# Quantised two-precision 3x3 convolution: band sizes 8, 6, 6, 8 and ScalarE's order over the last two bands

### Which function is being tuned?

```python
mask = repeat(block_mean(x, 8) >= 0.05, 8)
x_high = where(mask, x, EPS)
x_low  = where(mask, EPS, x)
y = conv3x3(quant_uint(x_high, 0.02, 8), quant_weight(w_high, 8)) \
  + conv3x3(quant_uint(x_low,  0.04, 4), quant_weight(w_low, 4))
# quant_uint(x, s, bits) = clip(round(x / s), 0, 2**bits - 1) * s
```

### Which lines change?

The row pairs are cut 8, 6, 6, 8 in place of 8, 8, 4, 8. The matmuls of bands 1 and 2 thus have 336 columns each, and the part of an image that goes by four products grows from 12 pairs to 14; the row differences start at pair 14 in place of 16. In ScalarE's order, `low_scaled(n, 3)` is taken apart for all images but the first: the copy of band 2's M1 to the shared tile now stands between the scaling of band 3's two inner banks and that of its two outer banks. The first image has no fast band and keeps its order.

```diff
--- before.py
+++ after.py
@@ -41,7 +41,7 @@
     PLANE = 2 * EVEN
     PAIRS = H // 2
 
-    BAND = ((0, 8), (8, 8), (16, 4), (20, 8))
+    BAND = ((0, 8), (8, 6), (14, 6), (20, 8))
     BANDS = len(BAND)
     N_MAX = 8 * W
     assert N_MAX <= 512 and sum(count for _, count in BAND) == PAIRS
@@ -545,13 +545,19 @@
                 if first_image(n) and band == 0:
                     act.wait_ge(s_ratio, 1)
                 if fast(n, band):
-                    act.wait_ge(s_low_inner, fast_index(n, band) + 1)
-                    scale_banks(first + 2, 2, band).then_inc(s_scaled_inner, 1)
-                    act.wait_ge(s_low, g + 1)
-                    scale_banks(first, 2, band).then_inc(s_scaled, 1)
+                    inner_scaled(n, band)
+                    outer_scaled(n, band)
                 else:
                     act.wait_ge(s_low, g + 1)
                     scale_banks(first, 3, band).then_inc(s_scaled, 1)
+
+            def inner_scaled(n, band):
+                act.wait_ge(s_low_inner, fast_index(n, band) + 1)
+                scale_banks(BANK[band % 2]["M1"], 2, band).then_inc(s_scaled_inner, 1)
+
+            def outer_scaled(n, band):
+                act.wait_ge(s_low, BANDS * n + band + 1)
+                scale_banks(BANK[band % 2]["M0"], 2, band).then_inc(s_scaled, 1)
 
             def shared_tile(n, band):
                 g = BANDS * n + band
@@ -604,8 +610,9 @@
                     quantise("l", 1, 1, 0)
                     low_scaled(n, 2)
                     quantise("l", 1, 1, 1)
-                    low_scaled(n, 3)
+                    inner_scaled(n, 3)
                     shared_tile(n, 2)
+                    outer_scaled(n, 3)
                     shared_tile(n, 3)
                     for q in range(2):
                         quantise("h", 1, 1, q)
```

### What does the profiler show before the change?

One profiled execution on the slowest core, in us unless ns is written; L12 is line 12 of the kernel. 1 busy time (PEld: TensorE's weight loads), 2 busy tenths in 40 slices (PEclk: granted clock), 3 DMA queues, 4 the chain that ended last, 5 costly groups with the idle time before them and its releaser, 6 DMA issues.

```text
span 630.7 us, 10727 instructions
## 1 busy us (share of the span) xinstructions
PE 607.5 (96%) x3564; PEld 341.7 (54%) x3564; DVE 574.6 (91%) x727; ACT 496.6 (79%) x524; POOL 85.7 (14%) x96
## 2 busy tenths in 40 slices
PE   4897899999999999999999999999999999999996
PEld 3554455555555555555555555555555555555553
DVE  6969999999999999999999999999999999999943
ACT  6886887787887788888778788778888877878543
POOL 4311211111101111011011111011101111100000
PEclk9998999999999999999999999999999999999999
DMA  7489999988799888879978878988778997891122
GB/s 279 154 250 249 257 297 275 270 236 256 261 301 291 246 243 243 241 271 298 283 225 244 238 258 283 301 255 244 216 239 275 300 292 230 235 264 74 77 102 103
DMA packets 48010, 152.25 MB, mean 241 GB/s; under 512 B 2688, under 2 KB 30048, under 8 KB 44032
## 3 DMA queue, kind: packets, MB, share of 16 engines
q1 hardware_dynamic: 14400, 103.95, 41.8%
q0 software_dynamic: 33600, 48.17, 37.9%
HBM read 100.73 MB, written 51.38 MB: 241 GB/s over the span
## 4 chain that ended last, share of the span: by engine, by line
PE 89%; DMA 7%; DVE 1%; ACT 1%; issue 1%; POOL 0%; DVEq 0%; SPq 0%; POOLq 0%
PE psum L387 88%; DMA halves<-x 6%; PE psum L371 1%; DMA wraw_l<-w_low 1%; ACT psum L540 0%; DVE middle L771 0%; DVE pooled L684 0%; ACT rounded_l L502 0%; DVE ybuf L778 0%; DVE w_max_l L653 0%; DVEq L68 0%; POOL halves L350 0%; ACT rounded_h L502 0%; ACT wT_h L520 0%; POOL bias L340 0%
## 5 line engine op out<-in xcount | busy, mean ns | idle before, releaser
L540 ACT ACTIVATE psum<-psum,ratio 128x448 f32<-128x448 f32 (+2 forms) x190 | 186.8, 986 | 103.3 <-PE psum L387 102.2
L387 PE MATMUL psum<-planes,wT_l 128*128 128x448 f16 (+1 forms) x792 | 163.0, 355 | 2.9 <-DVE ybuf L778 2.9
L387 PE MATMUL psum<-planes,wT_h 128*128 128x448 f16 (+1 forms) x792 | 163.0, 354 | 0.0
L387 PEld LDWEIGHTS psum<-planes,wT_l 128*128 128x128 f16 x792 | 76.8, 97 | 78.8 <-DVE ybuf L778 4.2
L387 PEld LDWEIGHTS psum<-planes,wT_h 128*128 128x128 f16 x792 | 76.3, 96 | 76.2 <-ACT wT_h L520 0.4
L502 ACT ACTIVATE rounded_l<-xbuf,inv_act_l 128x1568 int16<-128x1568 f32 (+1 forms) x64 | 101.7, 1591 | 4.4 <-DMA xbuf<-x 4.4
L502 ACT ACTIVATE rounded_h<-xbuf,inv_act_h 128x1568 int16<-128x1568 f32 (+1 forms) x64 | 101.8, 1594 | 0.0
L561 ACT ACTIVATE shared<-psum,bias,out_scale_h 128x448 f32<-128x448 f32 (+1 forms) x128 | 86.2, 674 | 13.8 <-PE psum L387 13.5
L778 DVE SCALAR_TENSOR_TENSOR ybuf<-psum,out_scale_h,shared 128x448 f32<-128x448 f32 x132 | 85.4, 677 | 8.6 <-ACT shared L561 5.9
L350 POOL DMA_DIRECT2D halves<-x x30 | 45.5, 1516 | 341.6 <-DMA halves<-x 341.6
L387 PE MATMUL psum<-rowsums,wT_h 128*128 128x448 f16 (+1 forms) x384 | 86.0, 332 | 1.8 <-ACT wT_h L520 1.7
(11 more groups left out here) (69 smaller groups left out, 484.7 us busy)
## 6 DMA issues: line engine op xcount, KB each, us to landing
xbuf<-x SPq DMA_DIRECT2D x31, 1568.0 KB, 8.4
halves<-x POOLq DMA_DIRECT2D x60, 784.0 KB, 10.8
y<-ybuf SPq DMA_DIRECT2D x32, 896.0 KB, 6.9
y<-ybuf SPq DMA_DIRECT2D x32, 672.0 KB, 7.1
xbuf<-x SPq DMA_DIRECT2D x1, 896.0 KB, 7.8
xbuf<-x SPq DMA_DIRECT2D x1, 672.0 KB, 4.9
wraw_l<-w_low SPq DMA_DIRECT2D x1, 576.0 KB, 3.7
wraw_h<-w_high SPq DMA_DIRECT2D x1, 576.0 KB, 6.1
```

Source lines behind the costliest of these rows:

```text
L387: last = nc.tensor.matmul(out, wT[k][:, mat, :], moving(k, p, band, row, dx), start=(k == "l" and j == 0), stop=(j == len(parts) - 1), ski ...
L540: return nc.scalar.activation(banks, banks, ACT.Identity, scale=ratio[:, 0:1])
```

### How fast was the old version?

| | |
|---|---|
| time, median of 3 runs | 629.69 us (629.45 to 631.88) |
| profiled execution | 632.37 us, its span 630.7 us |
| TensorE (PE) busy | 607.5 us, 96% |
| VectorE (DVE) busy | 574.6 us, 91% |
| ScalarE (ACT) busy | 496.6 us, 79% |
| GpSimd (POOL) busy | 85.7 us, 14% |
| mean granted TensorE clock | 0.996 |
| DMA traffic | 152.25 MB, mean 241 GB/s |

### What did the forecast say?

TensorE was taken to bound the steady loop; 0.29 us less per image over thirty images gave 8.7 us less, a little of which VectorE, nearly level, might lose: 621.5 us, range 618.8 to 625.5.

### What happened to the run time?

The edit saved 1.1% of the run time.

The changed kernel takes 624.55 us (median of 8 runs, 620.32 to 626.97), the kernel before beside it 630.79 us (median of 8 runs, 629.38 to 635.69). The ratio is 0.9892, with a 95% interval of 0.9863 to 0.9921: 1.1% faster, 5 to 9 us. The profiled execution took 621.01 us, its span is 619.3 us. Single executions of the kernel before lie several microseconds apart, but none of the 8 of the changed kernel took as long as the fastest of the 8 before.

What follows compares the result with a forecast made beforehand.

Steps and rivals of the forecast that it cites:

- The sum per image: TensorE matmuls of bands 1 and 2: 7.87 us in place of 8.16 us, so 0.29 us less per image.
- thirty images run in this regime: 8.7 us less: TensorE-bound steady loop: the 0.29 us gain per image was counted for thirty images, 8.7 us in all.
- VectorE's new load: VectorE differences and middle operations: about 0.6 us more per image against 0.94 us idle, about 18.28 of 18.33 us.
- What was said of ScalarE's order: ScalarE's shared tile comes sooner by about what is needed, the 0.98 us outer-bank scaling no longer standing before it.
- The way to the other side: VectorE's difference operations run slower, 0.5 us per image above 18.6 us: about 644 us; slower by over 0.5%: chance 0.03.
- ScalarE's later scaling: ScalarE's scaling still comes before band 3's outer products, with roughly half a microsecond to spare.

### Why was the prediction right or wrong?

The prediction was 621.5 us, with a range of 618.8 to 625.5, and faster; the kernel took 624.55 us beside 630.79 us. The direction and the mechanism held, and the measured gain, 6.2 us, is somewhat smaller than the forecast one, 8.2 us below the 629.69 us then on record.

**The main cause** of the gain is that TensorE streams fewer columns. Two more row pairs of each image go by four products (24 matmuls for the two parts) in place of three tiles (30 matmuls), and TensorE, which is busy throughout the loop, sets its pace. The period of an image fell from 18.626 to 18.340 us. With the new bands alone, and ScalarE's old order, it was 18.340 us as well, and the time 0.9875 of that of before; with half of the step (13 pairs in place of 12 or 14) it was 18.487 us. The granted clock was 1.00 in the loop of all these kernels.

**The sum per image was right.** It was 0.29 us, worked out from 193.3 ns for 448 columns and 98.3 ns for 224, with 336 columns read off the line between them at 145.8 ns. The trace of the changed kernel shows 145.7 ns and 0.286 us.

**The number of images that get it was too high.** The step that was mis-sized is "thirty images run in this regime: 8.7 us less". The traces show the full gain over 28 image periods, from the start of image 3 to that of image 31 (the first is image 0): 8.0 us. The two images before that lost some of it. The starts of images 1 and 3 in the changed kernel:

```profile
40.29 0.74 PE L387 MATMUL psum<-rowsums,wT_l 128*128 128x448 f16 x3
...
81.54 0.74 PE L387 MATMUL psum<-rowsums,wT_l 128*128 128x448 f16 x3
```

and in the kernel with the old bands and ScalarE's new order:

```profile
40.82 0.74 PE L387 MATMUL psum<-rowsums,wT_l 128*128 128x448 f16 x3
...
81.62 0.74 PE L387 MATMUL psum<-rowsums,wT_l 128*128 128x448 f16 x3
```

Images 1 and 2 took 41.25 us with the new bands and 40.80 us with the old: 0.45 us more, where two images at 0.286 us should have taken 0.57 us off. With the new bands and the old order of ScalarE they took 41.25 us too, and with 15 pairs by four products 41.63 us. TensorE's waits for VectorE's output rows from 38 to 101 us (us in total, times, longest), changed kernel:

```profile
PE psum L387 <- DVE ybuf L786: 3.9, 4, 2.0
```

and with the old bands and the new order:

```profile
PE psum L387 <- DVE ybuf L786: 3.0, 2, 1.8
```

So TensorE waits there for VectorE, to which the new bands give more to do. That this is the reason for the 0.45 us is argued from these waits; each figure is that of a single execution. The last image, from its first matmul to the end, took 24.24 us in the changed kernel and 24.26 us with the old bands and the new order: the last output store was issued 0.27 us sooner after the image's start, but it now carries 784 KB in place of 672 KB, and from its issue to the end 3.7 us passed in place of 3.5 us. That the larger store is the reason wasn't tested. So the change itself is worth 8.0 - 0.45 = about 7.5 us by the traces, within the measured interval of 5 to 9 us. That the difference of the two medians is 6.2 us is no more than scatter allows: single executions of before lay between 629.38 and 635.69 us.

Part of the scatter comes before image 3. The profiled execution of before reached it at 84.85 us and the one with the new order alone at 81.62 us, at the same period of 18.626 us afterwards. The waits of before from 38 to 101 us:

```profile
PE psum L387 <- DVE ybuf L778: 6.6, 4, 3.5
...
DVE pooled L684 <- DMA halves<-x: 5.8, 2, 5.4
```

VectorE waited there for pooling input to land, and TensorE for VectorE in turn. The 3.3 us by which the changed kernel's profiled execution came to image 3 sooner (81.54 us) thus aren't the change's: they are nearly the whole difference between 11.4 us and 8.0 us. What makes the landing late in some executions wasn't tested.

**VectorE's new load was read rightly, and it nearly decided the case.** About 0.6 us more work against 0.94 us of idle time was expected to bring VectorE to 18.28 us of an image of 18.33 us. In the trace it is about 18.24 us of 18.34 us, the period less about 0.1 us of waiting. The slack was real but close to its end: with one pair more by four products (15) VectorE became the bound, busy for 18.48 of 18.52 us, TensorE's weight loads waited for it 56 times from 75 to 600 us where they did so twice in the changed kernel, and the period rose again to 18.52 us, where TensorE alone would have needed 18.20 us.

**What was said of ScalarE's order was wrong in its use.** The prediction had the new order bring the shared tile, for which VectorE waited, sooner "by about what is needed". The tile does come sooner, by 0.46 us, but it wasn't needed. With the new bands and the old order VectorE waited for it only 0.12 us, since its extra differences keep it from arriving earlier, and that fitted into its slack: the period was the same 18.340 us. With the new order and the old bands the time was 629.12 us, a ratio of 0.9994 to before (0.9957 to 1.0031), VectorE's 0.94 us having become two waits for TensorE of 0.33 and 0.43 us. The idle time that the order was meant to remove was slack against TensorE and would have been used by more work anyway.

**The way to the other side did not occur.** That way was about 644 us, with VectorE's row differences running at a slower pace at their new place and length. Their durations refute it: 1.84 us for 3256 elements and 1.60 us for 2792 before, 0.57 ns per element in both. That ScalarE's later scaling would still come in time for band 3's outer products, with about half a microsecond to spare, held: it was 0.77 us.

### What carries over to other kernels?

When one engine is never idle in the loop, price a change by that engine's spacing from group start to group start, and then ask of every other engine whether its added work fits into its idle time; here a step of two row pairs fitted with 0.1 us left and a step of three did not. An idle time that names a releaser is not yet a cost: VectorE's 0.94 us wait for ScalarE could be taken away and the time stayed, because it was slack against TensorE. Multiply a gain per iteration only by the iterations in which the same engine bounds, and compare periods in the steady stretch rather than spans when the start scatters by more than a third of the gain.

### What did the runs show of the hardware that was not expected?

The start of a run scatters more than the steady loop. The kernel before and the one with the new order alone, which has the same bands, had the same period, 18.626 us, in their profiled executions and reached image 4 at 103.48 and 100.25 us. Of the six profiled executions two, of the kernel before and of the one with 13 pairs, had VectorE wait for pooling input (5.8 and 3.8 us in total) and reached image 4 at about 103.5 us, the other four at 99.8 to 100.4 us. These two are also the ones whose granted clock was 1.00 from 20 to 25 us, where it was 0.72 to 0.78 in the other four, a mix of the levels 2.4 and 1.2 GHz. Just before, from about 17 to 19 us, TensorE had idled for weights for 1.67 and 1.31 us in the two and for 1.84 to 2.08 us in the four. The two reached image 1 sooner, at 38.3 and 39.0 us in place of 40.2 to 40.8 us, and image 4 later. Whether the one leads to the other wasn't tested. In the steady loop the cost of a matmul was linear in its width down to 224 columns: 193.3, 145.7 and 98.3 ns for 448, 336 and 224 columns, although its weight load takes 97 ns by itself.
